# The opening stage of a two-layer language-model tower: frames on both halves of the partitions, another order of products and loads

## The chip, the cores and the metric

One Trainium2 chip, one of its cores. The metric is the device time of one execution in microseconds, as the median of several.

## The reference, cut to what matters

The model has a tokenizer stage and two layers of attention and feed-forward. The change touches the tokenizer stage and the preparation of the two feed-forward weights. 16 sequences of 256 tokens out of 64 are turned into h, 256 numbers per token: 179 come from an embedding table, 77 from the magnitudes of a short-time Fourier transform of the one-hot signal:

```python
sig = one_hot(input_ids, V)                      # per token value, a 0/1 signal of length 256
frames = reflect_pad(sig)[:, idx] * window       # 5 frames of 64 per sequence
spec = rfft(frames); m2 = re*re + im*im          # 33 frequencies
mag = where(m2 == 0, 0, sqrt(m2))
up = linear_interp(mag over frames, 256)
h = concat([emb_table[input_ids], up @ proj_w.T + proj_b])
```

Layer 0's feed-forward has a ternary weight (sign of w/scale, rounded, scale the mean of |w|). Layer 1's is `real(ifft(fft(x) @ w)) + bias`, which is a product with one real 256 x 256 matrix, made of w and cosine and sine tables.

## The kernel before, in words

The kernel is written in raw blocks: in each block every engine has its own list of instructions, and semaphores order them across engines. The engines meet at a block's end. The change is in the first block (lines 167 to 327), which is computed once; the attention of layer 0 starts in the next block, and all that follows runs unchanged.

The order in the first block is set by the order of the lines. `NB` = 16 sequences, `PAIRS` = 40 (80 frames, two to a pair), `V` = 64, `NFQ` = 33, `DS` = 77, `NK` = 2.

- SyncE (lines 168 to 183) issues loads: the small tables `ids_fr`, `iota_r`, `dft` and `window` (semaphore `in_fr`), then `iota_c` and `ids_all` (`in_ids`), then `wp`, `tok_l<-in_interp`, `tok_r<-in_emb` twice and `tok_r<-in_proj_b` twice (`in_tok`), then `ident`, `half` and `mask32` (`in_rest`).
- ScalarE (191 to 214) issues 16 loads: `cs` and `wri` (`in_fft`), `fw` (`in_ffn`), and 13 weights and biases of the layers (`in_rest`). Then it copies `prT` (203), squares the spectra in eight pieces (208), takes the roots (212) and copies `wf` (214).
- VectorE (216 to 269) multiplies the Fourier table by the window (222), makes the one-hot frames `hot_fr` by comparison in four pieces (227), the one-hot tokens `tok_l` (231), the sum of |w| (234), and then the squares' sum, the mask `live`, the floor and the product with `live` (238 to 244), copies the projection (247), makes the ternary weight (249 to 259) and copies eight groups of `h` out of PSUM (268).
- GpSimd (185 to 189) sums `habs` over the partitions.
- TensorE (272 to 327) does, in this order: the first mixing product, 16 matmuls of 256 columns (280, 282); the spectra, 40 matmuls of a 64-row frame pair with the 66 columns of `dftw` (293); the second mixing product, 8 matmuls (301, 303); the magnitude projection (312), 33 matmuls for sequences 0 to 7 on partitions 0 to 63 and 33 for the others on partitions 64 to 127; and the token products, 32 matmuls of 256 columns (325). A float32 matmul shows as two passes in the trace, each with its weight load.

The waits that matter here:

```python
pe.wait_ge(dft_ready, 1)
pe.wait_ge(pr_ready, 1)        # spectra, behind ScalarE's copy of prT
pe.wait_ge(mag_ready, 1)
pe.wait_ge(in_tok, 16 * 6)     # projection, behind all six loads of in_tok
pe.wait_ge(proj_ready, 1)
pe.wait_ge(hotT_ready, 1)
pe.wait_ge(wf_done, 1)         # token products
```

In the next block VectorE begins each sequence with `ln_statistics` (343 to 347) on h, GpSimd answers with `ln_rstd` (351, 353: an addition and a power), and VectorE scales `y` (358).

Of the kernel before, what the change touches and what calls it, by code (L numbers as in the profile page):

```python
# [19 lines left out]
F32 = mybir.dt.float32  # L20
# [6 lines left out]
P = 128  # L27
# [39 lines left out]
def build(nc, t):  # L67

    ctx = ExitStack()
    with ctx:  # L70
# [58 lines left out]
        with ExitStack() as tmp:  # L129
            ids_all = sb("ids_all", [V, NB * L], I32, tmp)  # L130
            ids_fr = sb("ids_fr", [NFFT, 2 * PAIRS], I32, tmp)
            iota_c = sb("iota_c", [V, 1], F32, tmp)
            iota_r = sb("iota_r", [NFFT, V], F32, tmp)
# [3 lines left out]
            hot_fr = sb("hot_fr", [NFFT, PAIRS * 2, V], F32, tmp)  # L137
            dft = sb("dft", [NFFT, 2, NFQ], F32, tmp)
            dftw = sb("dftw", [NFFT, 2 * NFQ], F32, tmp)
            window = sb("window", [NFFT, 1], F32, tmp)  # L140
# [14 lines left out]
            in_fr, in_ids, in_tok, in_fft, in_ffn, in_rest, zero_done = (sem(s) for s in (  # L155
                "in_fr", "in_ids", "in_tok", "in_fft", "in_ffn", "in_rest", "zero_done"))
# [6 lines left out]
            pr_ps, pr_ready, wf_ps, wf_done = sem("pr_ps"), sem("pr_ready"), sem("wf_ps"), sem("wf_done")  # L163
            FPB = PAIRS // 8
            NTILE = NB * NT

            with nc.Block() as block:
                @block.sync
                def _(sp):
                    for dst, src in ((ids_fr[:], t["ids_fr"]), (iota_r[:], t["iota"].partition_broadcast(NFFT)),  # L170
                                     (dft[:], t["dft"]), (window[:], t["window"])):
# [3 lines left out]
                    sp.wait_ge(zero_done, 1)  # L175
                    for dst, src in [(wp[:], t["wp"]), (tok_l[V:TOKR, :], t["interp"])] + \
                            [(tok_r[0:V, a, 0:DE], t["emb"]) for a in range(2)] + \
                            [(tok_r[TOKR - 1:TOKR, a, DE:D], t["proj_b"]) for a in range(2)]:
                        sp.dma_start(dst, src).then_inc(in_tok, 16)
                    for dst, src in ((ident[:], t["ident"]), (half[:], t["half"]),  # L180
                                     (mask32[:], t["mask"])):
                        sp.dma_start(dst, src).then_inc(in_rest, 16)
                    sp.wait_ge(in_rest, 16 * (3 + 6 * 2 + 1))

                @block.gpsimd
                def _(pool):

                    pool.wait_ge(habs_ready, 1)
                    pool.partition_all_reduce(hsum[:], habs[:], P, bass.bass_isa.ReduceOp.add).then_inc(hsum_ready, 1)

                @block.scalar
                def _(act):
                    act.dma_start(cs[:], t["cs"]).then_inc(in_fft, 16)
                    act.dma_start(wri[:], t["wri"]).then_inc(in_fft, 16)
                    act.dma_start(fw[:], t["fw"]).then_inc(in_ffn, 16)
                    for n in range(2):
                        for dst, name in ((wq, "wq"), (wk, "wk"), (wv, "wv"), (bq, "bq"), (bk, "bk")):
                            act.dma_start(dst[n][:], t[f"{name}{n}"]).then_inc(in_rest, 16)
                        act.dma_start(bv[n][:], t[f"bv{n}"].partition_broadcast(P)).then_inc(in_rest, 16)
                    act.dma_start(bf[:], t["bf"].partition_broadcast(P)).then_inc(in_rest, 16)  # L200
# [5 lines left out]
                    for n in range(8):  # L206
                        act.wait_ge(spec_ready, n + 1)
                        act.activation(sq[:, n * FPB:(n + 1) * FPB, :],
                                       bank(n)[:, 0:FPB * 2 * NFQ].rearrange("p (a f) -> p a f", a=FPB),
                                       ACT.Square).then_inc(sq_ready, 1)  # L210
                    act.wait_ge(m2_ready, 1)
                    act.activation(mag[:], mag[:], ACT.Sqrt).then_inc(root_ready, 1)
                    act.wait_ge(wf_ps, 1)
                    act.activation(wf[:], bank(4, 2)[:, :, 0:D], ACT.Copy, scale=1.0 / D).then_inc(wf_done, 1)

                @block.vector
                def _(dve):
                    s = Steps(7)
# [6 lines left out]
                    for n in range(4):  # L225
                        frames = slice(n * PAIRS // 2, (n + 1) * PAIRS // 2)
                        dve.tensor_tensor(hot_fr[:, frames], ids_fr[:, frames].unsqueeze(2).to_broadcast([NFFT, PAIRS // 2, V]),
                                          iota_r[:].unsqueeze(1).to_broadcast([NFFT, PAIRS // 2, V]),
                                          ALU.is_equal).then_inc(hot_fr_ready, 1)
                    dve.wait_ge(in_ids, 16 * 2)  # L230
                    dve.tensor_scalar(tok_l[0:V, :], ids_all[:], iota_c[:, 0:1], None, ALU.is_equal).then_inc(hotT_ready, 1)
# [3 lines left out]
                                      apply_absolute_value=True).then_inc(habs_ready, 1)  # L235

                    dve.wait_ge(sq_ready, 8)
                    dve.tensor_tensor(mag[:], sq[:, :, 0:NFQ], sq[:, :, NFQ:2 * NFQ], ALU.add).then_inc(ffn_step, 1)
                    dve.wait_ge(ffn_step, s.next())
                    dve.tensor_scalar(live[:], mag[:], 0.0, None, ALU.is_gt).then_inc(ffn_step, 1)  # L240
                    dve.wait_ge(ffn_step, s.next())
                    dve.tensor_scalar(mag[:], mag[:], 1e-34, None, ALU.max).then_inc(m2_ready, 1)
                    dve.wait_ge(root_ready, 1)
                    dve.tensor_tensor(mag[:], mag[:], live[:], ALU.mult).then_inc(mag_ready, 1)
                    dve.wait_ge(proj_ps, 1)
                    dve.wait_ge(in_tok, 16 * 6)
                    dve.tensor_copy(tok_r[V:V + PAIRS, :, DE:D], bank(0, 2)[V:V + PAIRS, :, 0:DS]).then_inc(proj_ready, 1)
# [13 lines left out]
                    dve.wait_ge(in_rest, 16 * (3 + 6 * 2 + 1))  # L261
# [3 lines left out]
                    for n in range(NTILE // 4):  # L265
# [3 lines left out]
                                        bank(4 + b0, 2)).then_inc(tok_done, 1)  # L269
# [3 lines left out]
                def _(pe):  # L273

                    pe.wait_ge(in_fft, 32)
                    for a in range(2):
# [9 lines left out]
                    pe.wait_ge(dft_ready, 1)  # L286
                    pe.wait_ge(pr_ready, 1)
                    for n in range(8):
                        if n % 2 == 0:
                            pe.wait_ge(hot_fr_ready, n // 2 + 1)  # L290
                        for i in range(FPB):
                            pair = n * FPB + i
                            last = pe.matmul(bank(n)[:, i * 2 * NFQ:(i + 1) * 2 * NFQ],
                                             hot_fr[:, 2 * pair:2 * pair + 2, :].rearrange("n a v -> n (a v)"),
                                             dftw[:], start=True, stop=True)
                        last.then_inc(spec_ready, 1)
                    pe.wait_ge(sq_ready, 8)
                    for o in range(NK):
                        cols = slice(o * P, o * P + P)
                        for k in range(NK):  # L300
                            pe.matmul(bank(4 + o)[:, 0:D], prT[:, 0, k, cols], cs[:, 0, k, :],
                                      start=k == 0, stop=False)
                            last = pe.matmul(bank(4 + o)[:, 0:D], prT[:, 1, k, cols], cs[:, 2, k, :],
# [3 lines left out]
                    pe.wait_ge(mag_ready, 1)  # L307
                    pe.wait_ge(in_tok, 16 * 6)
                    for a in range(2):
                        rows = slice(V * a, V * a + V)  # L310
                        for f in range(NFQ):
                            last = pe.matmul(bank(a)[V:V + PAIRS, 0:DS], mag[rows, :, f], wp[rows, f, :],
                                             start=f == 0, stop=f == NFQ - 1)
                    last.then_inc(proj_ps, 1)

                    pe.wait_ge(proj_ready, 1)
                    pe.wait_ge(hotT_ready, 1)
                    pe.wait_ge(wf_done, 1)
                    for n in range(NTILE // 4):
                        if n >= 2:  # L320
                            pe.wait_ge(tok_done, n - 1)
                        for i in range(4):
                            tile = 4 * n + i
                            out = bank(4 + 2 * (n % 2) + i // 2)[:, (i % 2) * D:(i % 2 + 1) * D]
# [1218 lines left out]
def host_arrays(inputs):  # L1543
# [8 lines left out]
    out["ids_fr"] = np.ascontiguousarray(ids[:, pos].reshape(2, PAIRS, NFFT).transpose(2, 1, 0).reshape(NFFT, 2 * PAIRS))  # L1552
# [3 lines left out]
    out["dft"] = np.stack([np.cos(ang), -np.sin(ang)], 1).astype(f)  # L1556
# [59 lines left out]
```

## Time and profile before

| what | us |
|---|---|
| median of 3 runs | 1954.66 |
| lowest and highest | 1950.1 and 1963.02 |
| the profiled execution | 1960.45 |
| its span, first to last instruction | 1958.7 |

The profile is of one execution. Times in it are microseconds from the start of the span. PE is TensorE, PEld its weight loads, DVE VectorE, ACT ScalarE, POOL GpSimd; SPq and ACTq are the sequencers of SyncE and ScalarE while they issue loads. PEclk is the clock that TensorE was granted, as a share of 2.4 GHz.

### The profile page before, as it was taken

How to read it: one execution, taken by the hardware profiler on the slowest of the kernel's cores; microseconds unless marked ns; L12 is line 12 of the kernel's file. 1: busy time of each engine (PE TensorE's matmuls, PEld its weight loads, DVE VectorE, ACT ScalarE, POOL GpSimd, SP SyncE). 2: the span in 40 equal slices, each digit the busy share in tenths (PEclk: the TensorE clock that was granted, in tenths of full speed). 3: DMA queues.
4: the chain of work that ended last, by engine and by line, in shares of the span. 5: the costliest groups of instructions: out<-in, count | busy, mean ns of one | idle time of the engine just before them, and what ended most of it. 6: DMA issues, size and time to landing. Idle time of an engine off the chain costs nothing. (4 is left out here: it accounts for less than half of the span.)

```text
span 1958.7 us, 41541 instructions
## 1 busy us (share of the span) xinstructions
PE 1674.3 (85%) x15606; PEld 1483.6 (76%) x15606; DVE 1277.4 (65%) x3682; ACT 1083.7 (55%) x2718; POOL 504.3 (26%) x1045
## 2 busy tenths in 40 slices
PE   6776774279999999999999999999946898888976
PEld 5655553169999999999999999999945777777764
DVE  2356776346777667766776677667655677777763
ACT  1047766046766676667666666767622444445533
POOL 0066664002222222222222222322211111111100
PEclk7688876579999999999999999999977999999997
DMA  4036878433123311332133203320004344443340
GB/s 143 2 106 172 236 197 253 129 87 89 34 57 87 88 48 42 87 88 55 36 87 88 70 21 88 88 72 2 2 1 130 99 121 130 142 127 119 116 136 17
DMA packets 100279, 180.92 MB, mean 92 GB/s; under 512 B 16421, under 2 KB 78501, under 8 KB 92165
## 3 DMA queue, kind: packets, MB, share of 16 engines
q1 hardware_dynamic: 97774, 174.72, 31.5%
q10 hardware_dynamic: 2304, 3.54, 0.6%
q8 instruction: 123, 2.02, 0.4%
q14 instruction: 78, 0.64, 0.1%
HBM read 112.55 MB, written 78.25 MB: 97 GB/s over the span
## 5 line engine op out<-in xcount | busy, mean ns | idle before, releaser
L840 POOL TENSOR_TENSOR ya<-ey,e 128x32 f32<-128x32 f32 x768 | 282.8, 379 | 800.7 <-ACT e L880 795.8
L1118 PE MATMUL ps<-ey 128*128 128x144 f32 x3072 | 415.4, 289 | 2.9 <-DVE ey L986 2.7
L1118 PEld LDWEIGHTS ps<-ey 128*128 128x128 f32 x3072 | 388.2, 190 | 13.3 <-DVE ey L986 12.9
L880 ACT ACTIVATE e<-ps 128x288 f32<-128x288 f32 x768 | 296.4, 419 | 147.1 <-PE ps L1118 113.7
L1142 PE MATMUL ps<-gu,e 128*128 128x144 f32 x2560 | 346.6, 289 | 0.4 <-DVE gu L974 0.4
L1142 PEld LDWEIGHTS ps<-gu,e 128*128 128x128 f32 x2560 | 322.7, 190 | 10.0 <-issue 9.3
L893 ACT ACTIVATE ey<-ps 128x288 f32<-128x288 f32 x640 | 247.8, 410 | 99.2 <-PE ps L1142 69.8
L974 DVE SCALAR_TENSOR_TENSOR gu<-ey,e 128x256 f32<-128x256 f32 x640 | 270.0, 422 | 0.0
L986 DVE SCALAR_TENSOR_TENSOR ey<-ey,ya 128x32 f32<-128x32 f32 x640 | 115.1, 189 | 188.1 <-ACT ey L893 170.5
L971 DVE SCALAR_TENSOR_TENSOR gu<-e,ey 128x32 f32<-128x32 f32 x768 | 158.8, 211 | 81.4 <-ACT e L880 76.9
L1427 PE MATMUL ps<-mask,identb 128*128 128x256 bf16 x512 | 143.6, 280 | 43.3 <-DVE nmax L1332 17.0
L1332 DVE TENSOR_REDUCE nmax<-ps 128x6 f32<-128x768 f32 x128 | 121.8, 952 | 65.0 <-PE ps L1430 64.9
L1273 ACT ACTIVATE pT<-ps 128x768 f32<-128x768 f32 x128 | 104.1, 813 | 67.9 <-PE ps L1430 67.9
L351 POOL TENSOR_TENSOR rstd<-mv,half 128x2 f32<-128x2 f32 x64 | 12.4, 194 | 487.2 <-DVE mv L347 413.7
L590 ACT ACTIVATE expo<-ps,nmax 128x128 f32<-128x128 f32 x256 | 90.4, 407 | 25.3 <-DVE nmax L625 25.3
L1427 PEld LDWEIGHTS ps<-mask,identb 128*128 128x128 bf16 x512 | 50.4, 98 | 64.9 <-DVE nmax L1332 24.0
L373 PE MATMUL ps<-yT,wq 128*128 128x256 f32 x256 | 88.8, 508 | 11.9 <-ACT yT L612 11.2
L365 PE MATMUL ps<-ident,y 128*128 128x128 f32 x256 | 45.5, 306 | 55.6 <-DVE y L358 55.4
L1011 PE MATMUL ps<-kstk,qlstk 96*128 96x256 bf16 x256 | 63.0, 282 | 27.4 <-DVE zc L935 19.8
L961 DVE SCALAR_TENSOR_TENSOR ey<-ps,minv,ident 128x256 f32<-128x256 f32 x128 | 60.9, 476 | 37.9 <-PE ps L1108 37.9
L373 PEld LDWEIGHTS ps<-yT,wq 128*128 128x128 f32 x256 | 63.4, 260 | 28.1 <-ACT yT L612 15.8
L854 ACT ACTIVATE p<-ps 128x1024 f32<-128x1024 f32 x64 | 65.5, 1024 | 31.9 <-PE ps L1037 31.9
(175 smaller groups left out, 3048.9 us busy)
## 6 DMA issues: line engine op xcount, KB each, us to landing
k_scratch<-k SPq DMA_DIRECT2D x16, 1024.0 KB, 5.4
k2n<-k_scratch SPq DMA_DIRECT2D x16, 1024.0 KB, 11.4
qstk<-tok_parts SPq DMA_DIRECT2D x16, 768.0 KB, 5.5
kstk<-tok_parts SPq DMA_DIRECT2D x16, 768.0 KB, 8.2
tok_parts<-partsb SPq DMA_DIRECT2D x32, 384.0 KB, 2.6
tok_parts<-tok_parts SPq DMA_DIRECT2D x32, 256.0 KB, 4.9
tok_parts<-partsb SPq DMA_DIRECT2D x32, 256.0 KB, 2.9
tok_parts<-partsa SPq DMA_DIRECT2D x16, 384.0 KB, 2.7
```

The lines of the kernel that those rows point to most:

```text
L373: last = pe.matmul(bank(out)[:, a * L:(a + 1) * L], w[:, k, a * P:(a + 1) * P], yT[:, k, :], start=k == 0, stop=k == NK - 1)
L840: pool.tensor_tensor(ya[:, a], ey[:, a, :, P:EW], e2[:, a, :, P:EW], ALU.add).then_inc(ya_done, 1)
L880: act.activation(e2[:, a], prod(a)[:, :, 0:EW], ACT.Copy).then_inc(sq_act, 1)
L893: act.activation(ey[:, a], prod(a)[:, :, 0:EW], ACT.Copy, scale=0.25).then_inc(cu_act, 1)
L971: last = dve.scalar_tensor_tensor(gu[:, a, :, P:EW], e2[:, a, :, P:EW], 0.25, ey[:, a, :, P:EW], ALU.mult, ALU.add)
L974: last = dve.scalar_tensor_tensor(gu[:, a, :, 0:P], ey[:, a, :, 0:P], 3.0, e2[:, a, :, 0:P], ALU.mult, ALU.add)
L986: dve.scalar_tensor_tensor(ey[:, a, :, P:EW], ey[:, a, :, P:EW], 4.0, ya[:, a], ALU.mult, ALU.add).then_inc(cu_dve, 1)
L1118: last = pe.matmul(prod(a)[:, i, 0:EW], ey[:, a, i, 0:P], ey[:, a, i, :], start=True, stop=True)
L1142: last = pe.matmul(prod(a)[:, i, 0:EW], e2[:, a, i, 0:P], gu[:, a, i, :], start=True, stop=True)
L1273: act.activation(pT[:, u % DEEP], st_banks[:, :, 0:W3], ACT.Exp, scale=0.25).then_inc(exp_done, 1)
L1332: dve.tensor_reduce(nmax[:, :, 2 * u:2 * u + 2].rearrange("p c j -> p j c"), s_banks[:, :, 0:W3].rearrange("p j (c n) -> p j c n", c=3), a ...
L1427: pe.matmul(out[:, 0:2 * P], identb[:], mask[:, int(transposed), :], start=True, stop=False)
```

## The change

The first block is reordered, and the frames are laid out anew.

- `ids_fr`, `iota_r`, `dft`, `window`, `dftw` and `hot_fr` now have 128 partitions: pairs 0 to 19 lie on partitions 0 to 63, pairs 20 to 39 on 64 to 127. The spectra are made in four quarters, each with matmuls that alternate between the two halves, half s writing to bank 4s + n.
- On TensorE the spectra come first, then the first mixing product, then the projection, whose matmuls alternate between the halves of the partitions and write to banks 4 and 5, then the second mixing product (banks 6 and 7), then the token products (banks 0 to 3). The token products no longer wait for the copy of `wf`.
- Sum, mask, floor and root of the magnitudes are done in two halves. The sum of |w|, the one-hot tokens and the ternary weight come behind them on VectorE.
- `wp` leads ScalarE's loads, which are then `wri`, `cs` and `fw`; the 13 weights and biases are issued by SyncE at the end of its list. The `emb` and `proj_b` loads come ahead of `ids_all` and `interp`.
- GpSimd does one power (`warm`) at the end of its list.

```diff
-            hot_fr = sb("hot_fr", [NFFT, PAIRS * 2, V], F32, tmp)
+            hot_fr = sb("hot_fr", [P, PAIRS, V], F32, tmp)
...
+                    sp.wait_ge(zero_done, 1)
+                    for dst, src in [(tok_r[0:V, a, 0:DE], t["emb"]) for a in range(2)] + \
+                            [(tok_r[TOKR - 1:TOKR, a, DE:D], t["proj_b"]) for a in range(2)]:
+                        sp.dma_start(dst, src).then_inc(in_tok, 16)
                     sp.dma_start(iota_c[:], t["iota_c"]).then_inc(in_ids, 16)
                     sp.dma_start(ids_all[:], t["ids"].partition_broadcast(V)).then_inc(in_ids, 16)
...
+                    sp.dma_start(tok_l[V:TOKR, :], t["interp"]).then_inc(in_tok, 16)
+                    for dst, src in ((ident[:], t["ident"]), (half[:], t["half"]), (mask32[:], t["mask"])):
+                        sp.dma_start(dst, src).then_inc(in_const, 16)
+                    for n in range(2):
+                        for dst, name in ((wq, "wq"), (wk, "wk"), (wv, "wv"), (bq, "bq"), (bk, "bk")):
+                            sp.dma_start(dst[n][:], t[f"{name}{n}"]).then_inc(in_rest, 16)
...
                     pool.partition_all_reduce(hsum[:], habs[:], P, bass.bass_isa.ReduceOp.add).then_inc(hsum_ready, 1)
+                    pool.wait_ge(in_const, 16 * 3)
+                    pool.tensor_tensor(warm[:], half[:, 2:4], half[:, 0:2], ALU.pow)
...
+                    act.dma_start(wp[:], t["wp"]).then_inc(in_tok, 16)
+                    act.dma_start(wri[:], t["wri"]).then_inc(in_fft, 16)
                     act.dma_start(cs[:], t["cs"]).then_inc(in_fft, 16)
-                    act.dma_start(wri[:], t["wri"]).then_inc(in_fft, 16)
                     act.dma_start(fw[:], t["fw"]).then_inc(in_ffn, 16)
...
+                    for n in range(QUARTERS):
+                        act.wait_ge(spec_ready, n + 1)
+                        for s in range(HALVES):
+                            act.activation(quarter(sq, s, n),
+                                           bank(QUARTERS * s + n)[:, 0:FPB * 2 * NFQ].rearrange("p (a f) -> p a f", a=FPB),
+                                           ACT.Square).then_inc(sq_ready, 1)
...
+                    pe.wait_ge(dft_ready, 1)
+                    for n in range(QUARTERS):
+                        pe.wait_ge(hot_fr_ready, n + 1)
+                        for i in range(FPB):
+                            for s in range(HALVES):
+                                pair, rows = n * FPB + i, slice(s * NFFT, (s + 1) * NFFT)
+                                last = pe.matmul(bank(QUARTERS * s + n)[:, i * 2 * NFQ:(i + 1) * 2 * NFQ],
+                                                 hot_fr[rows, 2 * pair:2 * pair + 2, :].rearrange("n a v -> n (a v)"),
+                                                 dftw[rows, :], start=True, stop=True)
+                        last.then_inc(spec_ready, 1)
+
                     pe.wait_ge(in_fft, 32)
+                    pe.wait_ge(sq_ready, HALVES * QUARTERS)
...
+                    pe.wait_ge(mag_ready, 2)
+                    pe.wait_ge(in_tok, 16 * 6)
+                    for f in range(NFQ):
+                        for a in range(2):
+                            rows = slice(V * a, V * a + V)
+                            last = pe.matmul(bank(4 + a)[V:V + PAIRS, 0:DS], mag[rows, :, f], wp[rows, f, :],
+                                             start=f == 0, stop=f == NFQ - 1)
+                    last.then_inc(proj_ps, 1)
...
                     pe.wait_ge(proj_ready, 1)
                     pe.wait_ge(hotT_ready, 1)
-                    pe.wait_ge(wf_done, 1)
```

How the rows of the program stand, at the three places that the text below speaks of. On TensorE, the first block before (names are output<-inputs; ps is PSUM):

```order
L280 MATMUL ps<-cs,wri 128x256 [waits in_fft]
L282 MATMUL ps<-cs,wri 128x256
...
L293 MATMUL ps<-dftw,hot_fr 128x66 [waits hot_fr_ready,pr_ready,dft_ready]
...
L301 MATMUL ps<-cs,prT 128x256 [waits sq_ready]
...
L312 MATMUL ps<-wp,mag 40x77 [waits in_tok,mag_ready]
L312 MATMUL ps<-wp,mag 40x77 x65
L325 MATMUL ps<-tok_r,tok_l 128x256 [waits wf_done,hotT_ready,proj_ready]
```

and the same block now:

```order
L299 MATMUL ps<-dftw,hot_fr 128x66 [waits hot_fr_ready,dft_ready]
...
L310 MATMUL ps<-cs,wri 128x256 [waits sq_ready,in_fft]
L312 MATMUL ps<-cs,wri 128x256
...
L321 MATMUL ps<-wp,mag 40x77 [waits in_tok,mag_ready]
L321 MATMUL ps<-wp,mag 40x77 x65
L329 MATMUL ps<-cs,prT 128x256 [waits pr_ready]
...
L343 MATMUL ps<-tok_r,tok_l 128x256 [waits hotT_ready,proj_ready]
```

The spectra moved ahead of the first mixing product, and the second mixing product moved behind the projection. On SyncE, the loads before:

```order
L172 DMA window<-in_window 64x1
L173 DMA iota_c<-in_iota_c 64x1
L174 DMA ids_all<-in_ids 64x4096
L179 DMA wp<-in_wp 128x2541 [waits zero_done]
L179 DMA tok_l<-in_interp 41x4096
L179 DMA tok_r<-in_emb 64x179 x2
L179 DMA tok_r<-in_proj_b 1x77 x2
L182 DMA ident<-in_ident 128x128
L182 DMA half<-in_half 128x4
L182 DMA mask<-in_mask 128x512
L167 UNCONDITIONAL_BRANCH [waits in_rest]
```

and now:

```order
L183 DMA window<-in_window 128x1
L187 DMA tok_r<-in_emb 64x179 [waits zero_done]
L187 DMA tok_r<-in_emb 64x179
L187 DMA tok_r<-in_proj_b 1x77 x2
L188 DMA iota_c<-in_iota_c 64x1
L189 DMA ids_all<-in_ids 64x4096
L190 DMA tok_l<-in_interp 41x4096
L192 DMA ident<-in_ident 128x128
L192 DMA half<-in_half 128x4
L192 DMA mask<-in_mask 128x512
L195 DMA wq<-in_wq 128x512
L195 DMA wk<-in_wk 128x512
```

wp left this queue, emb and proj_b moved ahead of interp, and the weights follow the mask, 13 loads in all. On GpSimd, the end of the first block and the start of the next before:

```order
L189 ISA
L189 ISA hsum<-habs 128x1 [waits habs_ready]
L167 UNCONDITIONAL_BRANCH
L546 UNCONDITIONAL_BRANCH [waits barrier_Pool_Activation_PE_DVE_SP_gather]
L351 ISA
L351 TENSOR_TENSOR rstd<-mv,half 128x2 [waits lm_ln_stat]
```

and now:

```order
L204 ISA
L204 ISA hsum<-habs 128x1 [waits habs_ready]
L206 ISA
L206 TENSOR_TENSOR warm<-half 128x2 [waits in_const]
L178 UNCONDITIONAL_BRANCH
L564 UNCONDITIONAL_BRANCH [waits barrier_Pool_Activation_PE_DVE_SP_gather]
L369 TENSOR_TENSOR rstd<-mv,half 128x2 [waits lm_ln_stat]
```

The ISA instruction that stood ahead of the first rstd stands ahead of warm.

## Rows read from the trace of the kernel before

**Rows 1.** The profile page, its first line.

```profile
span 1958.7 us, 41541 instructions
```

**Rows 2.** Timeline, 0 to 95 us: start, length, engine, line, operation, idle before.

```profile
7.17 1.22 PE L280 MATMUL ps<-cs,wri 128*128 128x256 f32 x2 [7.17 <-DMA wri<-in_wri]
...
9.18 5.68 DVE L227 TENSOR_TENSOR hot_fr<-ids_fr,iota_r 64x1280 f32<-64x1280 int32 x4
...
22.00 1.02 ACT L203 ACTIVATE prT<-ps 128x1024 f32<-128x1024 f32 x1
...
40.96 1.22 PE L301 MATMUL ps<-cs,prT 128*128 128x256 f32 x2 [0.54 <-ACT sq L208]
...
45.60 1.53 DVE L244 TENSOR_TENSOR mag<-mag,live 128x1320 f32<-128x1320 f32 x1 [1.37 <-ACT mag L212]
...
50.69 15.84 PE L312 MATMUL ps<-wp,mag 64*40 64x77 f32 x132 [4.00 <-DMA tok_r<-in_proj_b]
...
66.95 16.74 PE L325 MATMUL ps<-tok_r,tok_l 105*128 105x256 f32 x64 [0.41 <-DVE tok_r L247]
...
83.73 1.22 DVE L268 COPY h<-ps 128x1024 f32<-128x1024 f32 x1 [0.50 <-PE ps L325]
```

**Rows 3.** Timeline, 87 to 96 us, VectorE's statistics and GpSimd's answers.

```profile
87.63 0.24 DVE L347 BATCH_NORM_AGGREGATE mv<-stats 128x2 f32<-128x6 f32 x2
92.85 0.18 POOL L351 TENSOR_TENSOR rstd<-mv,half 128x2 f32<-128x2 f32 x1 [73.47 <-issue]
95.40 0.24 DVE L347 BATCH_NORM_AGGREGATE mv<-stats 128x2 f32<-128x6 f32 x2
95.72 0.19 POOL L351 TENSOR_TENSOR rstd<-mv,half 128x2 f32<-128x2 f32 x1 [1.86 <-DVE mv L347]
```

**Rows 4.** DMA view of 30 to 40 us: packets, MB, share of 16 engines.

```profile
q1 hardware_dynamic: 15, 0.25, 5.8%
```

**Rows 5.** DMA view of 40 to 50 us: GB/s in 40 equal slices.

```profile
GB/s 0 74 0 0 74 0 8 66 0 66 0 0 74 0 8 66 0 74 0 0 74 0 0 74 0 8 66 0 8 66 0 74 0 0 19 25 27 18 16 19
```

**Rows 6.** Window, 0 to 20 us: busy time of each engine, PEclk, DMA share, GB/s.

```profile
0.00:20.00 20.00, 9.02 (x32) 7.33 (x32) 9.28 (x8) 0.00 (x0) 0.59 (x5) 1.00 0.88 254
```

**Rows 7.** Timeline, loads that took long to issue; DMA view, when bf landed.

```profile
9.33 13.79 SPq L182 DMA_DIRECT2D mask<-in_mask  x1
8.60 6.14 ACTq L198 DMA_DIRECT2D bk<-in_bk  x1
16.60 4.07 ACTq L200 DMA_DIRECT2D bf<-in_bf  x1
...
bf<-in_bf ACTq DMA_DIRECT2D x1, 128.0 KB, 35.3
```

**Rows 8.** Groups by line and shape: busy us, mean ns of one, idle before.

```profile
L293 PE MATMUL ps<-dftw,hot_fr 64*128 64x66 f32 x80 | 17.3, 417 | 6.9 <-issue 6.9
L293 PEld LDWEIGHTS ps<-dftw,hot_fr 64*128 64x128 f32 x80 | 17.1, 329 | 7.3 <-issue 7.3
L312 PE MATMUL ps<-wp,mag 64*40 64x77 f32 x132 | 15.8, 321 | 4.0 <-DMA tok_r<-in_proj_b 4.0
```

**Rows 9.** Windows, TensorE's stretches: columns as in rows 6, the clock ahead of DMA.

```profile
26.00:40.00 14.00, 14.00 (x67) 14.00 (x67) 0.00 (x0) 2.67 (x6) 0.00 (x0) 0.50 0.07 28
40.90:44.70 3.80, 3.74 (x9) 3.04 (x10) 3.23 (x3) 1.72 (x3) 0.00 (x0) 0.50 0.07 29
52.60:66.50 13.90, 13.90 (x113) 13.66 (x111) 0.00 (x0) 0.00 (x0) 0.00 (x0) 0.50 0.00 1
66.95:72.30 5.35, 5.35 (x13) 4.23 (x14) 3.92 (x9) 0.00 (x0) 0.00 (x0) 0.50 0.00 0
73.37:83.73 10.36, 10.32 (x48) 8.74 (x46) 7.34 (x6) 0.00 (x0) 0.00 (x0) 1.00 0.00 0
```

**Rows 10.** Timeline, TensorE near 1541 us: column slots of 32.

```profile
1540.74 0.64 PE L1465 MATMUL ps<-pT,va 128*32 128x256 f32 x8
1541.19 0.40 PE L1467 MATMUL ps<-pT,va 128*32 128x128 f32 x8
```

More of the change, by code:

```diff
@@ L130, in build @@
             ids_all = sb("ids_all", [V, NB * L], I32, tmp)
[L131 removed]
+            ids_fr = sb("ids_fr", [P, PAIRS], I32, tmp)
             iota_c = sb("iota_c", [V, 1], F32, tmp)
[L133 removed]
+            iota_r = sb("iota_r", [P, V], F32, tmp)
             TOKR = V + PAIRS + 1
@@ L136, in build @@
             tok_r = sb("tok_r", [TOKR, 2, D], F32, tmp)
-            hot_fr = sb("hot_fr", [NFFT, PAIRS * 2, V], F32, tmp)
-            dft = sb("dft", [NFFT, 2, NFQ], F32, tmp)
-            dftw = sb("dftw", [NFFT, 2 * NFQ], F32, tmp)
-            window = sb("window", [NFFT, 1], F32, tmp)
+            hot_fr = sb("hot_fr", [P, PAIRS, V], F32, tmp)
+            dft = sb("dft", [P, 2, NFQ], F32, tmp)
+            dftw = sb("dftw", [P, 2 * NFQ], F32, tmp)
+            window = sb("window", [P, 1], F32, tmp)
+            warm = sb("warm", [P, 2], F32, tmp)
             sq = sb("sq", [P, PAIRS, 2 * NFQ], F32, tmp)
@@ L169, in _ @@
                 def _(sp):
-                    for dst, src in ((ids_fr[:], t["ids_fr"]), (iota_r[:], t["iota"].partition_broadcast(NFFT)),
+                    for dst, src in ((ids_fr[:], t["ids_fr"]), (iota_r[:], t["iota"].partition_broadcast(P)),
                                      (dft[:], t["dft"]), (window[:], t["window"])):
                         sp.dma_start(dst, src).then_inc(in_fr, 16)
+                    sp.wait_ge(zero_done, 1)
+                    for dst, src in [(tok_r[0:V, a, 0:DE], t["emb"]) for a in range(2)] + \
+                            [(tok_r[TOKR - 1:TOKR, a, DE:D], t["proj_b"]) for a in range(2)]:
+                        sp.dma_start(dst, src).then_inc(in_tok, 16)
                     sp.dma_start(iota_c[:], t["iota_c"]).then_inc(in_ids, 16)
                     sp.dma_start(ids_all[:], t["ids"].partition_broadcast(V)).then_inc(in_ids, 16)
[L175 to L183, printed above, removed]
+                    sp.dma_start(tok_l[V:TOKR, :], t["interp"]).then_inc(in_tok, 16)
[4 more added lines that the diff above has]
+                            sp.dma_start(dst[n][:], t[f"{name}{n}"]).then_inc(in_rest, 16)
+                        sp.dma_start(bv[n][:], t[f"bv{n}"].partition_broadcast(P)).then_inc(in_rest, 16)
+                    sp.dma_start(bf[:], t["bf"].partition_broadcast(P)).then_inc(in_rest, 16)
+                    sp.wait_ge(in_rest, 16 * (6 * 2 + 1))
                 @block.gpsimd
@@ L235, in _ @@
                                       apply_absolute_value=True).then_inc(habs_ready, 1)
[L237 to L247, printed above, removed]
+                    dve.wait_ge(in_ids, 16 * 2)
+                    dve.tensor_scalar(tok_l[0:V, :], ids_all[:], iota_c[:, 0:1], None, ALU.is_equal).then_inc(hotT_ready, 1)
                     dve.wait_ge(hsum_ready, 1)
@@ L300, in _ @@
                         for k in range(NK):
-                            pe.matmul(bank(4 + o)[:, 0:D], prT[:, 0, k, cols], cs[:, 0, k, :],
+                            pe.matmul(bank(6 + o)[:, 0:D], prT[:, 0, k, cols], cs[:, 0, k, :],
                                       start=k == 0, stop=False)
-                            last = pe.matmul(bank(4 + o)[:, 0:D], prT[:, 1, k, cols], cs[:, 2, k, :],
+                            last = pe.matmul(bank(6 + o)[:, 0:D], prT[:, 1, k, cols], cs[:, 2, k, :],
                                              start=False, stop=k == NK - 1)
                     last.then_inc(wf_ps, 1)
[L307 to L314, printed above, removed]
                     pe.wait_ge(proj_ready, 1)
                     pe.wait_ge(hotT_ready, 1)
-                    pe.wait_ge(wf_done, 1)
                     for n in range(NTILE // 4):
```

80 lines of the change are left out of this document (39 added, 41 removed).

## Prediction

> **What bounds the kernel now.** I read the page first [rows 1]: one core, a span of 1958.7 us in an execution of 1960.45 us. The change touches only the opening stage, so what it is worth is read from the stretch 0 to 95 us. The timeline of that stretch [rows 2] shows a nearly serial chain: PE multiplies the mixing matrices from 7.17, waits for ScalarE's prT (22.00 to 23.02), does the spectra in 17.3 us until 40.42, the second mixing product from 40.96, the magnitude projection (L312) from 50.69 to 66.53, and the token products (L325) from 66.95; the last copy to h ends at 84.95. VectorE then has its first statistics at 87.87, but GpSimd's first instruction of the next stage starts at 92.85 [rows 3].
>
> The place that matters most is the 4.00 us in which PE waits at 50.69 for a DMA of in_tok. The magnitudes were ready at 45.60 + 1.53 = 47.13; the loads were later. The DMA view of 30 to 40 us says which [rows 4]: the SP queue moves 15 packets of 0.25 MB together, about 16 KB each, with 5.8% of 16 engines. That is one engine (1/16 is 6.25%) carrying tok_l<-in_interp, whose rows are 16 KB; it has 41 of them. At 10 us for 15 packets, some of it other queues' packets, 41 need 27.3 us at most; I take 26.7. In the view of 40 to 50 us the bursts stop at about 48.3 [rows 5]; then come small rows queued behind, and PE starts at 50.69. So before, the spectra were not what held the projection back in the end: this load was, by 3.5 us.
>
> **Loads, part by part.** Before, the interp load follows ids_all (1024 KB) and wp (1270.5 KB) on SP's queue, beside ScalarE's 16 loads. Now wp leads ScalarE's queue, and wq to bf, 13 loads, move to SP's queue behind interp, as do ident, half and mask. What can stand ahead of interp on its engine shrinks. By the window of 0 to 20 us [rows 6] the core moved 254 GB/s: 5.1 MB by 20 us, which is about where interp began (48.3 less 26.7 is 21.6, a little earlier since it shared the engine at first). Now ahead of it or beside it are wp, wri, cs, fw, ids_all, emb twice and the doubled small tables: 1270 + 512 + 768 + 256 + 1024 + 90 + 86 = 4006 KB, 4.1 MB. At 5.1 MB in 20 us that takes 16 us. Interp then ends at 16 + 26.7 = 42.7, nothing of in_tok is queued behind it, and the projection can start at 43.0. Bounds: 40.5 (the bytes ahead in 13.5 us; one engine alone moves 16 KB in 0.65 us, which for 16 engines is 400 GB/s, so there is room above the mean) and 46 (the other loads slow it, or ids_all starts late). That is 50.69 - 43.0 = **-7.7**.
>
> SP now issues 13 more loads behind interp. Its mask load took 13.79 us to issue, ScalarE's bk 6.14 and bf 4.07 [rows 7], so some will block again. Nothing on SP waits behind them except the end of the block, and nothing needs wq to bf before it. Before, bf landed at 16.60 + 35.3 = 52; now I put it at 46 to 56. The cover is the rest of the stage, to about 72. ScalarE is free at about 3 us instead of 20.67.
>
> **Spectra.** The frames become 128 rows by 640 columns, four times; the old ones, 64 by 1280, took 1.42 us each (5.68 for four). Half the columns is about 0.75 each. They began at 9.18; with twice the rows to load I allow 9 to 13. PE's 40 spectral matmuls took 17.3 us, of which weight loads filled 17.1 [rows 8]. If the two row halves run together it is 8.65 us, if not 17.3. Start at 13 + 0.75 and take 17.3: spectra end at 31, squares 0.9 later, then the roots (6.7 us from the last spectrum to mag before) at 38, and the first mixing product (16 matmuls at 0.432 us, and half of a cold stretch, both below: 9.4 us) at 41.4. Even this ends before 43.0. So spectra, squares, roots, frames, table loads and the first mixing product cost nothing and save nothing further: the interp load covers them. That is why a shorter chain of some 20 us is worth only 7.7.
>
> **Projection.** 66 matmuls, before 33 on partitions 0 to 63 and then 33 on 64 to 127, 15.84 us, nearly all at a granted clock of 0.50 [rows 9], which is 1.2 GHz. Now the halves alternate, into banks 4 and 5. No row has two row halves at once. The nearest has column slots: L1465, four slots of 32 columns, eight passes from 1540.74 to 1541.19, 0.056 us a pass, where a 256-column pass that has the array to itself takes 0.216 (L325 at full clock: 24 matmuls of two passes in 10.36 us) [rows 9, 10]. The array does run separate parts at once. Bounds: 16.2 us (113 passes in 13.9 us, cold, one after another) and 4.2 (both halves, full clock). I take both halves at the cold pace, 8.4: **-7.4**.
>
> The Trainium skill's TensorEngine Tiling (Key Properties) says that tiles work independently and that only a change of tiling mode drains the engine; alternating halves keeps one mode. By it the term is -7.4; without it, +0.4. No run here shows row halves yet.
>
> The gap for VectorE's copy (0.42 us, 66.53 to 66.95) goes under the second mixing product: **-0.4**.
>
> **Second mixing and tokens.** The 8 second mixing matmuls, beside the waiting roots before, now stand between projection and tokens. Together 40 matmuls of 256 columns at 0.432 us are 17.3 us at full clock. The clock, after idling or after the 64-row matmuls, was 0.50 for the first 3.8 us of L301 and 5.4 us of L325 [rows 9]; half of that is lost, 1.9 to 2.7. So 19.5 us, against 16.78 for tokens alone (66.95 to 83.73): **+2.7**. Moving them keeps the tokens warm but is a loss by itself, since they filled idle time.
>
> **GpSimd.** Its first rstd started 92.85 - 87.87 = 4.98 us after the statistics; the next time the same instruction followed by 0.1 [rows 3]. The order shows an ISA instruction ahead of it, which now stands ahead of `warm`. It waits for ident, half and mask, which land about 44, so the 5 us pass by 50, under PE's work: **-4.9**. Bounds: 0 (the wait was the stage change itself) and -5.0.
>
> Habs, the sum over partitions and the ternary weights (2.3 us on VectorE) lie between 24 and 43, where VectorE waits anyway.
>
> **Sum.** -7.7 - 7.4 - 0.4 + 2.7 - 4.9 = **-17.7 us**. Against the profiled execution's own 1960.45 that is 1942.8. The median of the runs is 1954.66, 5.8 lower; -17.7 from it gives **1937 us**, 0.9% less. Nothing after 95 us changes.
>
> **Rivals.**
> (a) The clock rises in the projection, because both halves are at work. Against it: L293, with 64 rows, ran 17 us at 0.50 without a gap [rows 9]; for it: every full-height stretch rose. Four us cold, then twice as fast: 6.2 instead of 8.4, and the 40 matmuls at 17.3 instead of 19.5: -4.4 more, **1932.5**.
> (b) The row halves do not overlap: 16.2 instead of 8.4, -17.7 + 7.8 = -9.9: **1945**.
> (c) The loads' order makes no difference: the engine that carries interp ends when it did, projection at 50.7 less the 1.5 of rows no longer behind it. The sum loses 6.2: -11.5, **1943**. Against it: the engine's bytes ahead of interp do fall by a fifth. The Trainium skill's DMA: Bandwidth & Descriptors (Issuing engines are not separate DMA queues) says that loads of all issuers share the 16 engines and interleave, so that another issuer saves only issue time; that speaks for (c), as the total is unchanged.
> (d) Slower: alternating halves empties the array at each matmul. Then a pass takes its own duration, 0.321 us for L312 and 0.417 for L293 [rows 8]: projection 132 x 0.321 = 42.4 us (+34), spectra 80 x 0.417 = 33.4, which ends them at 46, mixing at 55, and moves the projection's start by +12. -17.7 + 34 + 12 = +28: **1983**. It decides once a pair costs 0.40 us more than the 0.13 assumed. Against it is L1465, which switches slots at each pass.
>
> **How the numbers follow.** Forecast 0.55, (a) 0.18, (b) 0.13, (c) 0.09, (d) 0.05. One per cent, about what a measurement of this kernel tells from no change (its three runs span 0.7%), is 19.5 us. The forecast is 1.8 short of it, with a landing uncertain by 2.5 each way: a third of it (0.19) lies beyond. (a) is beyond, 0.18. Faster by over 1%: 0.37. Within: 0.36 + 0.13 + 0.09 = 0.58. Slower: 0.05. Range: down to (a) with interp at 40.5, 1930, less 4 for the spread of medians: 1926; up to (b), 1945, plus 4: 1949.
>
> **What would show it.** PE idle before the projection, ended by a DMA, at 41 to 46; DMA share again near 0.06 from about 16 to 43; the projection in 8.4 us, tokens ending at 71; GpSimd's first rstd within 0.3 us of the statistics. It is wrong if the projection is released by mag, or starts near 49, or takes 16.

## The result, and the profile after

The changed kernel takes 1943.49 us (median of 8 runs, 1941.31 to 1949.75) beside 1959.19 for the kernel before (8 runs, 1950.1 to 1972.01). The ratio is 0.9921, 95% interval 0.9893 to 0.9948: faster by 0.8%. Forecast was 1937 and 0.9% less.

The page of the changed kernel, first line:

```profile
span 1940.1 us, 41548 instructions
```

The span is 18.6 us shorter. Below is the timeline of its opening (columns as in [rows 2]).

```profile
13.63 0.26 DVE L236 TENSOR_SCALAR dftw<-dft,window 128x66 f32<-128x66 f32 x1 [12.25 <-DMA window<-in_window]
...
14.76 8.80 PE L299 MATMUL ps<-dftw,hot_fr 64*128 64x66 f32 x80 [14.76 <-DVE hot_fr L241]
...
24.53 1.19 PE L310 MATMUL ps<-cs,wri 128*128 128x256 f32 x2 [0.96 <-ACT sq L218]
...
34.04 1.02 ACT L225 ACTIVATE prT<-ps 128x1024 f32<-128x1024 f32 x1 [6.91 <-PE ps L312]
...
45.29 6.94 PE L321 MATMUL ps<-wp,mag 64*40 64x77 f32 x132 [11.29 <-DMA tok_l<-in_interp]
...
52.17 0.70 PE L329 MATMUL ps<-cs,prT 128*128 128x256 f32 x2
...
55.73 13.98 PE L343 MATMUL ps<-tok_r,tok_l 105*128 105x256 f32 x64
...
69.74 1.22 DVE L286 COPY h<-ps 128x1024 f32<-128x1024 f32 x1 [0.50 <-PE ps L343]
...
73.64 0.24 DVE L365 BATCH_NORM_AGGREGATE mv<-stats 128x2 f32<-128x6 f32 x2
...
73.96 0.20 POOL L369 TENSOR_TENSOR rstd<-mv,half 128x2 f32<-128x2 f32 x1 [27.20 <-DVE mv L365]
```

What to see: TensorE has finished the first mixing product by 34 and then waits 11.29 us, longer than the 4.00 before [rows 2]. Before, the wait ended with the small rows queued behind interp; now it ends with tok_l<-in_interp itself. The DMA view of 30 to 40 us shows it: bursts of one engine and nothing else of size, as in [rows 4].

```profile
GB/s 0 66 0 0 66 0 0 66 0 66 0 66 0 0 66 0 68 2 0 66 0 66 0 0 66 0 66 0 66 0 0 66 0 66 0 1 69 0 66 0
...
q1 hardware_dynamic: 286, 0.26, 7.5%
```

The windows of TensorE's stretches (spectra, projection at its two clocks, second mixing, tokens; columns as in [rows 9]):

```profile
45.30:49.70 4.40, 4.40 (x70) 4.40 (x72) 0.00 (x0) 0.00 (x0) 0.74 (x1) 0.50 0.61 212
49.70:52.10 2.40, 2.40 (x68) 2.39 (x64) 0.00 (x0) 0.00 (x0) 0.00 (x0) 1.00 0.06 15
52.20:55.70 3.50, 3.50 (x18) 3.11 (x17) 0.89 (x3) 0.00 (x0) 0.00 (x0) 1.00 0.00 0
55.70:69.70 14.00, 14.00 (x65) 11.97 (x63) 8.57 (x7) 0.60 (x1) 0.00 (x0) 1.00 0.00 0
```

The projection ran 4.4 us at 1.2 GHz and the rest at 2.4. From its first rstd on, the kernel before needs 1958.7 - 92.85 = 1865.9 us and the changed one 1940.1 - 73.96 = 1866.1: between these two executions the whole difference lies in the opening.

### The profile page after: what moved, and what is told of

Read it like the earlier page. It is cut to its first block and busy times, and to the rows that moved or that the text cites. A ratio compares the mean times of both kernels' runs of the same rounds, so it can differ in the third digit from the quotient of the medians.

```text
span 1940.1 us, 41548 instructions
## 1 busy us (share of the span) xinstructions
PE 1653.4 (85%) x15606; PEld 1464.3 (75%) x15606; DVE 1274.4 (66%) x3686; ACT 1085.4 (56%) x2719; POOL 514.2 (27%) x1046
## 6 DMA issues: line engine op xcount, KB each, us to landing
k2n<-k_scratch SPq DMA_DIRECT2D x16, 1024.0 KB, 11.6
```

## The experiments

All times are read as in the tables above. "First rstd" is GpSimd's first instruction of the next stage, the end of the opening. Where a run is single, it is judged by its trace: what follows the first rstd took 1857.5 to 1871.4 us over the profiled runs of this study, though the program there is the same, so a single time is uncertain by about that much.

| kernel | projection starts | its length | first rstd | time, us (runs) | ratio to before |
|---|---|---|---|---|---|
| before | 50.69 | 15.84 | 92.85 | 1959.19 (8) | 1 |
| changed | 45.29 | 6.94 | 73.96 | 1943.49 (8) | 0.9921 |
| e1_split | 34.75 | 5.12 | 61.60 | 1929.53 (4) | 0.9849 (0.981 to 0.9888) |
| e2_before_split | 44.70 | 9.78 | 78.30 | 1947.14 (10) | 0.9929 (0.9905 to 0.9953) |
| e3_seq | 47.29 | 16.65 | 88.25 | 1947.62 (1) | |
| e4_no_warm | 45.06 | 6.57 | 77.57 | 1947.64 (1) | |
| e5_before_alt | 51.59 | 7.28 | 83.27 | 1951.46 (1) | |
| e6_wf_first | 45.55 | 6.82 | 71.12 | 1931.8 (1) | |
| e7_tables_first | 34.83 | 5.12 | 61.68 | 1930.32 (4) | 0.9858 (0.9809 to 0.9907) |
| e8_spec_seq | 36.83 | 5.12 | 63.68 | 1936.87 (1) | |
| e9_mix_first | 27.16 | 6.55 | 55.45 | 1924.79 (6) | 0.9821 (0.9792 to 0.9851) |
| e10_seq_timed | 45.21 | 16.66 | 85.65 | 1953.33 (10) | 0.997 (0.9947 to 0.9994) |
| e11_old_loads | 51.19 | 6.45 | 79.37 | 1946.89 (10) | 0.995 (0.9924 to 0.9976) |

**e1_split: the interp load on more engines.**

```diff
-                    sp.dma_start(tok_l[V:TOKR, :], t["interp"]).then_inc(in_tok, 16)
+                    for r0, r1 in ((0, 32), (32, 40), (40, 41)):
+                        sp.dma_start(tok_l[V + r0:V + r1, :], t["interp"][r0:r1]).then_inc(in_tok, 16)
```

> The changed kernel, with the interp load cut into 32, 8 and 1 rows, which can use more DMA engines than the 41 rows did. Theory (one DMA engine carrying interp holds the projection of the changed kernel back): the 11.3 us wait goes, the projection follows the first mixing product at about 34.0 us instead of 45.3, runs at full clock in about 4.0 us instead of 6.9, and the run is 14 us shorter, about 1929 beside 1943. Rival (the loads are held back by the bytes of all 16 engines, or by another load of in_tok): the DMA wait before the projection stays above 5 us and the gain is under 6 us.

```profile
34.75 5.12 PE L322 MATMUL ps<-wp,mag 64*40 64x77 f32 x132
39.80 0.70 PE L330 MATMUL ps<-cs,prT 128*128 128x256 f32 x2
...
61.60 0.20 POOL L370 TENSOR_TENSOR rstd<-mv,half 128x2 f32<-128x2 f32 x1 [22.38 <-DVE mv L366]
```

There is no idle time left ahead of the projection. 14.0 us shorter than the changed kernel, as expected; only the projection ran 5.12 us where I had about 4.0. One DMA engine held the changed kernel back. The Trainium skill's DMA: Bandwidth & Descriptors (Why a DMA increments its semaphore by 16 and not by 1) says that a load is spread over the largest number of engines up to 16 that divides its slowest dimension: 41 rows give 1, 32 give 16. The runs agree: 7.5% of 16 engines over 30 to 40 us with 41 rows, and a wait of 11.29 us that went with the cut.

**e2_before_split: the same cut in the kernel before.** The edit is the same, in SyncE's list before.

> The kernel before, with the same cut of the interp load. Theory: the projection starts when the magnitudes are ready, at 47.1 instead of 50.7, so 3.6 us are gained and no more; the order of the products holds it from there. Rival (the load, not the order, was what made the opening long): 10 us or more.

The theory failed, and the rival came true. The gain is 13.9 us by the ratio, not 3.6, nearly that of the whole change, and 14.55 by the first rstd. The timeline:

```profile
18.21 1.28 ACT L204 ACT_TABLE_LOAD   x1 [18.21 <-issue]
...
20.63 17.30 PE L294 MATMUL ps<-dftw,hot_fr 64*128 64x66 f32 x80 [3.73 <-issue]
...
44.70 9.78 PE L313 MATMUL ps<-wp,mag 64*40 64x77 f32 x132
...
54.90 3.72 PE L326 MATMUL ps<-tok_r,tok_l 105*128 105x256 f32 x16 [0.41 <-DVE tok_r L248]
```

and the windows of projection and tokens:

```profile
44.70:54.50 9.80, 9.78 (x133) 9.63 (x132) 0.00 (x0) 0.60 (x1) 0.00 (x0) 1.00 0.01 2
54.90:69.00 14.10, 13.65 (x62) 11.73 (x63) 10.95 (x15) 0.00 (x0) 0.00 (x0) 1.00 0.00 0
```

Three things came together. ScalarE finished issuing its loads at 18.2 instead of 20.7, so spectra and magnitudes came 2.5 us earlier. The wait at the projection went, 3.5 us. And without that wait TensorE stayed at its full clock through projection and tokens: 9.78 us instead of 15.84 for the same order of the same matmuls, and tokens to the last copy's start in 14.8 instead of 16.8. 6.0 + 6.1 + 2.0 is 14.1. Of this the late load's wait and the half clock behind it make 11.6 (3.5 + 6.1 + 2.0); the other 2.5 is ScalarE's earlier start. In the kernel before, the clock fell not in the wait but 1.2 us into the projection, as its windows show (start and end, length, TensorE's busy time, granted clock, DMA share, GB/s):

```profile
50.00:51.00 1.00, 0.31 (x4) 1.00 0.07 23
51.00:52.00 1.00, 1.00 (x16) 0.95 0.03 6
52.00:53.00 1.00, 1.00 (x11) 0.50 0.00 0
```

With no wait ahead of the same matmuls it did not fall at all.

**e3_seq and e10_seq_timed: the projection in the old order.** The second is the first, timed.

```diff
-                    for f in range(NFQ):
-                        for a in range(2):
+                    for a in range(2):
+                        for f in range(NFQ):
                             rows = slice(V * a, V * a + V)
```

> The changed kernel, with the projection's 66 matmuls in the old order, 33 of one half and then 33 of the other. Theory (the alternation lets the halves run together): the projection takes 15 to 16.5 us instead of 6.9, at a clock of 0.50 to its end, and the second mixing product begins at half clock: 8 to 10 us for the projection and 2 more for what follows, 1953 to 1956. Rival (the projection is short because the clock was higher, not because the halves overlap): it takes about 8 us and the clock rises all the same.

> The same kernel as e3_seq (the changed kernel, projection not alternating), timed in rounds, since its one run was only 5.7 us longer than the changed kernel while its first rstd came 14.3 us later. Theory (the end of the opening counts in full, and the one run had luck in the clock of the stage behind it): median 1955 to 1959 beside the changed kernel's 1943.5. Rival (the stage behind the opening gives back part of a delay): 1947 to 1951.

```profile
47.29 16.65 PE L321 MATMUL ps<-wp,mag 64*40 64x77 f32 x132 [11.20 <-DMA tok_l<-in_interp]
63.87 1.22 PE L329 MATMUL ps<-cs,prT 128*128 128x256 f32 x2
```

16.65 us instead of 6.94: the alternation makes the halves run together. The clock stayed at half through all of it. The first rstd came 14.3 us later than in the changed kernel in one profile and 11.7 in the other; by the medians the cost is 9.8, just between the ranges that I gave to theory and rival, and at the lower end of the 1953 to 1956 of e3. The time from first rstd to the end was 1857.5 in the first profile and 1866.6 in the second, so most of the first run's short time came from what follows the opening, which the edit does not touch; whether some of the missing 2 us of the medians is given back there, these runs do not tell.

**e4_no_warm: no power at the end of GpSimd's list.** The two lines of `warm` are left out.

> The changed kernel without the power at the end of GpSimd's list. Theory (an ISA instruction ahead of the first tensor operation takes 5 us, wherever it stands): GpSimd's first rstd starts 4.9 us after the statistics instead of 0.1, and the run is 4.9 us longer. Rival (the 5 us were the change of stage on GpSimd, and went because its list was done early): no difference.

```profile
73.04 0.24 DVE L363 BATCH_NORM_AGGREGATE mv<-stats 128x2 f32<-128x6 f32 x2
77.57 0.19 POOL L367 TENSOR_TENSOR rstd<-mv,half 128x2 f32<-128x2 f32 x1 [46.51 <-issue]
```

The gap from the statistics (73.28) to the first rstd is 4.3 us instead of 0.1, although GpSimd had been idle for 46 us: that its list was done early does not take the wait away. The increase is 4.2, somewhat under the 4.9 forecast. Other runs show the wait by itself. In e1_split the constants had landed by 24.7 and the sum over partitions ended at 31.46, yet `warm` started only at 38.49:

```profile
38.49 0.73 POOL L207 TENSOR_TENSOR warm<-half 128x2 f32<-128x2 f32 x1 [7.03 <-issue]
```

In e7_tables_first, e8_spec_seq and e9_mix_first it is 7.07, 7.08 and 7.08. So the first tensor operation after the sum over partitions starts some 7 us later than its inputs allow, wherever it stands. At the start of the next block about 3 us of this lie under VectorE's own first instructions, and 4 to 5 show (in e4 the last copy of h ends at 70.36 and the first rstd starts at 77.57). The rows put it beside the ISA instruction; that this instruction is the cause, no run here separates.

**e5_before_alt: the alternation alone, in the kernel before.** The inverse of e3's edit.

> The kernel before, with one edit: the projection's 66 matmuls alternate between the halves. Theory (alternation alone makes the halves run together): the projection takes 6.5 to 8.5 us instead of 15.84, starting at 50.7 as before; the first rstd comes 7 to 9 us earlier, near 85. Rival (the overlap needs the changed kernel's banks 4 and 5 or its load order): 15 us again.

```profile
51.59 7.28 PE L312 MATMUL ps<-wp,mag 64*40 64x77 f32 x132 [6.29 <-DMA tok_r<-in_proj_b]
```

7.28 instead of 15.84 us, in the old banks and with the old loads; first rstd 9.6 us earlier, where I had 7 to 9. The projection gives 8.6 and the tokens, now wholly at full clock, 2.0, less a start that was 0.9 later.

**e6_wf_first: the second mixing product ahead of the projection.** The block of `pr_ready` and its 8 matmuls stands ahead of the block of `mag_ready`.

> The changed kernel, with the second mixing product ahead of the projection, in the time that TensorE waits for the interp load. Theory (it is on the path where it stands now and would be covered there): the projection starts at 45.3 as now, the token products follow it 3.5 us earlier than now, and the last copy of h ends near 67.5 instead of 70.96. Rival (the clock falls back instead, since TensorE's work before the tokens is only the 64-row projection): the first token products run at half clock and the gain is 0 to 2 us.

```profile
45.55 6.82 PE L331 MATMUL ps<-wp,mag 64*40 64x77 f32 x132 [6.75 <-DMA tok_l<-in_interp]
...
52.78 14.08 PE L343 MATMUL ps<-tok_r,tok_l 105*128 105x256 f32 x64 [0.42 <-DVE tok_r L278]
```

Tokens start 2.95 us earlier than in the changed kernel: the 3.5 us of the product, less the 0.42 of VectorE's copy, which it had covered. The first rstd is 2.8 us earlier. The tokens ran at full clock, since it rose within the projection. So the place where the change put this product costs 3 us. The single time of 1931.8 is 11.7 us under the changed kernel's; the rest of that lies behind the first rstd (1858.9 us to the end, beside 1866.1), where the edit changes nothing.

**e7_tables_first: e1_split, ScalarE's loads behind the small tables.**

```diff
+                    act.wait_ge(in_fr, 16 * 4)
                     act.dma_start(wp[:], t["wp"]).then_inc(in_tok, 16)
```

> The changed kernel with the interp load cut as in e1_split, and ScalarE issuing its four loads only when the four small tables have landed. Theory (the small tables land 4.6 us later than before, 13.6 against 9.0, because their many small rows take turns with wp's rows of 10 KB on the same DMA engines; and in e1_split TensorE is busy from the first spectrum to the last token product, so its start counts in full): the tables land by 5 to 7 us, spectra start near 7, and the run is 6 to 9 us shorter than e1_split, 1920 to 1923. Rival (the tables take that long by their own 128 rows each): they land at 11 or later and the run gains under 2 us. What would spoil it: cs and wri land after 17 and the first mixing product waits.

```profile
4.49 0.26 DVE L238 TENSOR_SCALAR dftw<-dft,window 128x66 f32<-128x66 f32 x1 [3.11 <-DMA window<-in_window]
...
25.82 1.22 PE L312 MATMUL ps<-cs,wri 128*128 128x256 f32 x2 [11.39 <-DMA cs<-in_cs]
```

The tables landed at 4.5 instead of 13.6, and the spectra started at 5.63. But cs landed at 25.8, so the gain was given back in full: 1930.3 beside 1929.5. What I had named as spoiling it did.

**e8_spec_seq: spectra of a quarter five by five.** In e1_split, the loop over the halves stands outside the loop over the five pairs.

> e1_split with each quarter's spectra in the order of five matmuls of one half, then five of the other, instead of alternating. Theory (the alternation lets the two halves' weight loads run together): the spectra take 17.3 us instead of 8.8, and everything behind them on TensorE is 8.5 us later; last copy of h at 67 instead of 58.6. Rival (the halves overlap only in the multiplying, or the order does not matter within the queue): 9 to 12 us.

```profile
L300 PE MATMUL ps<-dftw,hot_fr 64*128 64x66 f32 x80 | 11.8, 423 | 15.1 <-DVE hot_fr L242 15.1
```

11.8 us, between 8.8 alternating and 17.3 before, and the projection starts 2.1 us later than in e1_split, not 8.5. The theory (17.3) is wrong, and 11.8 lies in the rival's range, but neither of the rival's reasons fits: were the order of no matter, it would be 8.8, and if only the multiplying overlapped, the weight loads would still fill 17.1 [rows 8]. They filled 11.6, at the same length of each:

```profile
L300 PEld LDWEIGHTS ps<-dftw,hot_fr 64*128 64x128 f32 x80 | 11.6, 326 | 15.0 <-DVE dftw L237 15.0
```

Five of one half followed by five of the other overlap in part. How far apart two matmuls may stand in the list to run together these runs do not tell.

**e9_mix_first: e7_tables_first, with wri and cs ahead of wp.**

> e7_tables_first with ScalarE's loads in the order wri, cs, wp, fw. Theory (in e7_tables_first the early start was given back since cs stood behind wp and took turns with SyncE's loads: 1.27 + 0.5 + 0.77 MB and as much again from SyncE, at 254 GB/s, is 20 us after 4.5): now only wri and cs and as much again stand ahead, 2.6 MB, 10 us, so the first mixing product starts at 15 to 16, the projection at 25 to 27, the last copy of h ends near 50 and the run is 7 to 9 us shorter than e1_split, 1920 to 1923. Rival (the DMA engines are so full with SyncE's loads that the order on ScalarE's queue hardly matters): the mixing product waits to 20 or later, or the projection waits for wp, and the gain is under 4 us.

```profile
15.39 1.19 PE L312 MATMUL ps<-cs,wri 128*128 128x256 f32 x2 [0.96 <-ACT sq L220]
...
27.16 6.55 PE L323 MATMUL ps<-wp,mag 64*40 64x77 f32 x132 [1.88 <-DMA tok_l<-in_interp]
...
55.45 0.20 POOL L371 TENSOR_TENSOR rstd<-mv,half 128x2 f32<-128x2 f32 x1 [16.72 <-DVE mv L367]
```

The mixing product starts at 15.4 as expected, and the first rstd is 6.15 us earlier than in e1_split; 1924.79, the best of all, 1.8% under before. By the medians it is 4.7 us shorter than e1_split, short of the 7 to 9 forecast. A wait of 1.88 us came back, and behind it the half clock in the projection (6.55 instead of 5.12), 3.3 us together; the difference between 6.15 and 4.7 no run explains.

**e11_old_loads: the changed kernel with the loads of before.** SyncE's and ScalarE's lists of loads as before; all else as changed.

> The changed kernel with the loads in the order and on the queues of the kernel before. Theory (the new order of loads is worth the earlier start of interp, and no more): the projection starts at 49.5 to 51.5 instead of 45.3, so the opening is 4 to 6 us longer, 1948 to 1950 beside 1943.5. Rival (the order of loads gives nothing, since the loads are the same bytes on the same engines): the projection starts at 44 to 47.

```profile
51.19 6.45 PE L320 MATMUL ps<-wp,mag 64*40 64x77 f32 x132 [19.02 <-DMA tok_r<-in_proj_b]
```

The projection starts 5.9 us later than in the changed kernel; first rstd 5.4 later; 3.4 by the medians, 1946.9, just under the 1948 to 1950 forecast. TensorE was ready at 32 and waited 19.02 us. Without the new order of loads, the shorter chain was worth nothing at the projection's start (51.19, beside 50.69 before).

## Why the prediction was right, and where its terms were off

| term | forecast | measured | from |
|---|---|---|---|
| start of the projection | -7.7 | -5.4 | 50.69 to 45.29 |
| projection | -7.4 | -9.0 | 15.84 to 6.88 (45.29 to 52.17) |
| gap of the copy | -0.4 | -0.4 | none ahead of 52.17 |
| second mixing and tokens | +2.7 | +0.8 | 16.78 to 17.57 (52.17 to 69.74) |
| GpSimd | -4.9 | -4.9 | 4.98 to 0.08 |
| sum | -17.7 | -18.9 | first rstd 92.85 to 73.96 |

**Loads.** The mechanism was as put: one engine carries interp, its wait is the only one that counts, and a chain of products 20 us shorter turns into more waiting. e1, e2 and e11 show it from three sides. The start was mis-sized by 2.3 us. In the DMA view of 20 to 42 us, when nothing else with rows of 8 KB or more was left, 581 less 547 is 34 packets of that size:

```profile
DMA packets 581, 1.06 MB, mean 48 GB/s; under 512 B 301, under 2 KB 301, under 8 KB 547
```

That is 0.65 us a row, the pace that I took, though wq, wk and wv landed in between. So from 20 us on the load was not slowed. The last such packet lies between 43.75 and 44.0, and 41 rows at that pace put the start, as an estimate, at 17.3 to 17.5 instead of 16. The projection started 1.3 us behind the last row, where I had allowed 0.3.

**Rival (c)**, that the order makes no difference, would have put the start at 49.2. It was 45.3, and 51.2 with the old order. It fell, though e11 puts the worth of the order at 3.4 to 5.9 us, not 7.7. What counted was what stood ahead of interp on its one engine, and that the total of all engines does not tell. The Trainium skill's DMA: Bandwidth & Descriptors (Issuing engines are not separate DMA queues) says that the loads of all issuers interleave on the same 16 engines. No run here speaks against that.

**Projection and rival (b).** Both halves at half clock was the right price: 70 passes in 4.4 us at 0.50 is 0.063 a pass, 8.3 us for 132, beside the 8.4 forecast (half of the 16.2 that I worked from is 8.1). My lower bound of 4.2 at full clock was too low: e1 took 5.12. e3 and e5 show that the alternation does it and needs nothing else of the change. (b) and (d) are refuted: 0.063 us a pass alternating beside 0.126 one after the other (e10: 16.66 for 132) leaves no room for a drain between the halves.

**Rival (a)**, the clock, came true in good part, and I had it at 0.18. The clock rose 4.4 us into the projection, so it took 6.9, and mixing and tokens ran at full clock throughout: 17.6 where (a) said 17.3. Forecast and (a) differ by 4.4 us; 3.5 of them came (1.5 and 1.9). It more than balanced the late landing of 2.3. That the sum of the opening came within 1.2 us of the forecast is therefore luck in part: two errors of opposite sign, and a rise of the clock that I had counted as a rival. In e3, 16.65 us of the same matmuls one after another did not raise it.

**Spectra.** "The range of 9 to 13" for the tables' landing was too low: 13.6. The cover that I named hid that. e7 shows why: with ScalarE's large loads held back they land at 4.5. That the two row halves run together, 8.8 us instead of 17.3, was right. A rival stands beside it, since the clock column of the windows reads 1.00 during these spectra and read 0.50 before [rows 9]. The length of single instructions decides it:

```profile
L299 PE MATMUL ps<-dftw,hot_fr 64*128 64x66 f32 x80 | 8.8, 419 | 14.8 <-DVE hot_fr L241 14.8
L299 PEld LDWEIGHTS ps<-dftw,hot_fr 64*128 64x128 f32 x80 | 8.6, 329 | 14.7 <-DVE dftw L236 14.7
```

A pass took 419 ns and a weight load 329, beside 417 and 329 before [rows 8], so the clock was the same half and the halves overlap. The column cannot be trusted so early: it also reads 1.00 for the first 20 us before [rows 6], where the matmul at 7.17 took the same 1.22 us as the one at 40.96 at 0.50 [rows 2, 9]. The first mixing product ended at 34, not 41.4, since I had added all upper bounds.

**Second mixing product.** "A loss by itself" is right and measured: 3 us (e6).

**GpSimd.** As put; e4 takes it back and finds 4.2, and the wait as a whole is 7 us. Weights: bf was issued at 44.90 and landed 6.2 us later, 51.1, in the range of 46 to 56 and under cover.

**The level.** -17.7 was taken from 1954.66; with five more runs the median of before is 1959.19, and -15.7 leads to 1943.5. The measured share, 0.8%, and the forecast one, 0.9%, agree better than the two levels: of the 6.5 us between 1937 and 1943.5, 4.5 are that median and 2.0 the saving. The opening shrank by 18.9 us in the profiled executions, the medians by 15.7. The medians of before lie between 1957.13 and 1960.87 in the later sets of runs, so a part of these 3.2 us can be noise; no run says how much.

## What to carry to other kernels

Where an engine waits for a load, look at the share of the DMA engines during the wait: 6% of 16 is one engine, and the row count of the load is the first suspect; cutting 41 rows into 32, 8 and 1 was worth nearly as much in the old kernel (13.9 us) as rebuilding the stage (15.7). A chain that is shortened behind such a load only waits longer, so find what lands last before reordering products. A wait on TensorE can cost its length and then the half clock behind it, so price both: here 3.5 us of waiting cost 11.6. Behind every wait for the load ahead of the projection, of 1.88 to 19.02 us, a part of the projection ran at half clock; in the three profiled without that wait and with the alternation (e1, e7, e8) it took 5.12 us, all at full clock.

## What the runs showed of the hardware that I had not expected

- The same 132 passes of 64 rows took 16.65 us (one half after the other, half clock), 9.78 (the same at full clock), 6.94 (alternating, rising in between) and 5.12 (alternating, full clock). At full clock alternation is worth 1.9 times.
- TensorE kept its full clock through 9.8 us of 64-row matmuls in sequence when it entered them without a pause (e2), and did not reach it in 16.65 us of the same when it entered them at half clock (e3).
- Spectra five by five took 11.8 us, alternating 8.8, all in one half 17.3, with weight loads of 0.33 us each in all three: weight loads of the two halves overlap too, and the overlap does not need strict alternation.
- Small tables land late beside large rows: four tables of 86 KB together at 13.6 us beside ScalarE's loads, wp first, and at 4.5 with those held back (e7).
- The first tensor operation of GpSimd after the sum over partitions started 7.03 to 7.08 us after it, with its inputs long there (e1, e7, e8, e9).
- A load that sits on one engine holds back the sequencer that issued it: in the changed kernel SyncE's wq, wk, wv, bq, bk and bv took 6.29, 7.25, 5.25, 5.25, 4.84 and 3.64 us to issue while interp ran, 32.5 in all, and 7.5 in all with interp cut (e1). In the kernel before, the mask took 13.79 us to issue, with interp cut 0.44 (e2). It is not the only cause: single loads took up to 5.90 us to issue in e2 as well. Two of the changed kernel's:

```profile
9.23 6.29 SPq L195 DMA_DIRECT2D wq<-in_wq  x1
...
15.57 7.25 SPq L195 DMA_DIRECT2D wk<-in_wk  x1
```
